# Gathers issued at most two pairs ahead of the sums that use them

## The diff under test

GpSimd waits, ahead of each pair of gathers from the third on, for the sum two pairs back: the pair with number p (counted over all routed rows) is issued when sum p - 2 has been made. The count of gathers and their data are as before. All entries of the table of ticks are laid out anew; shown here are the gathers, the sums, the loads and stores of the blocks and the outputs.

```diff
     TICK = dict(
-        load=(492, 522, 553, 585, 615, 650, 682, 715, 744, 781, 816, 848, 892, 928),
-        store=(583, 646, 648, 680, 713, 775, 812, 814, 846, 923, 926, 981, 1009, 1022),
-        out=(951, 1011, 1013, 1024, 1093, 1138, 1140, 1149),
+        load=(489, 520, 550, 582, 613, 645, 678, 710, 739, 781, 812, 851, 881, 918),
+        store=(580, 643, 676, 708, 733, 735, 772, 779, 849, 941, 945, 971, 991, 1011),
+        out=(770, 943, 1013, 1044, 1087, 1132, 1134, 1144),
...
-        gat=(835, 840, 845, 850, 855, 860, 865, 870, 875, 880, 885, 890, 895, 900, 905, 910, 915, 920, 925, 934, 939, 944,
-            949, 954, 1040, 1045, 1050, 1055, 1060, 1065, 1070, 1075, 1080, 1085, 1090, 1095, 1100, 1105, 1110, 1115),
+        gat=(797, 802, 807, 812, 817, 822, 850, 855, 860, 865, 876, 881, 887, 892, 919, 924, 935, 940, 945, 950, 958, 963,
+            973, 978, 1029, 1034, 1039, 1044, 1054, 1059, 1064, 1069, 1074, 1079, 1084, 1089, 1096, 1101, 1106, 1111),
...
-        comb=(872, 875, 877, 883, 928, 931, 934, 937, 943, 960, 963, 988, 1058, 1072, 1077, 1087, 1100, 1107, 1128, 1131),
+        comb=(815, 848, 851, 874, 885, 917, 933, 936, 957, 971, 991, 1038, 1052, 1057, 1071, 1081, 1095, 1101, 1123, 1126),
...
@@ in the loop over due("gat", t) of GpSimd @@
                         if m >= 2:
                             pool.wait_ge(s_o, m - 1)
+                    if i == 0 and n >= 4:
+
+                        pool.wait_ge(s_mix, n // 2 - 1)
                     g_.indirect_dma_start(out=yg[m % 2][:, j, i, :], out_offset=None, in_=y_slots[GROUP_OF[b]],
```

More of the change, by code:

```diff
@@ L98, in adaln_mlstm_moe_kernel @@
     TICK = dict(
-        load=(492, 522, 553, 585, 615, 650, 682, 715, 744, 781, 816, 848, 892, 928),
-        store=(583, 646, 648, 680, 713, 775, 812, 814, 846, 923, 926, 981, 1009, 1022),
-        out=(951, 1011, 1013, 1024, 1093, 1138, 1140, 1149),
-        n0p=(37, 63, 328),
+        load=(489, 520, 550, 582, 613, 645, 678, 710, 739, 781, 812, 851, 881, 918),
+        store=(580, 643, 676, 708, 733, 735, 772, 779, 849, 941, 945, 971, 991, 1011),
+        out=(770, 943, 1013, 1044, 1087, 1132, 1134, 1144),
@@ L103, in adaln_mlstm_moe_kernel @@
+        n0p=(37, 63, 266),
         rest=(82,),
[L104 to L107, removed]
-        gat=(835, 840, 845, 850, 855, 860, 865, 870, 875, 880, 885, 890, 895, 900, 905, 910, 915, 920, 925, 934, 939, 944,
-            949, 954, 1040, 1045, 1050, 1055, 1060, 1065, 1070, 1075, 1080, 1085, 1090, 1095, 1100, 1105, 1110, 1115),
@@ L110, in adaln_mlstm_moe_kernel @@
[L110 to L153, removed]
@@ L154, in adaln_mlstm_moe_kernel @@
-        list=(472, 688),
-        places=(645, 856),
-        comb=(872, 875, 877, 883, 928, 931, 934, 937, 943, 960, 963, 988, 1058, 1072, 1077, 1087, 1100, 1107, 1128, 1131),
-        yb=(580, 608, 641, 676, 709, 741, 778, 795, 832, 889, 923, 978, 1006, 1019),
+        rms=(78, 141, 214, 305, 389, 482, 585, 695),
+        rs1=(162, 250, 327, 399, 503, 608, 723, 898),
+        scat=(331, 336, 341, 346, 351, 356, 361, 366, 378, 383, 393, 403, 408, 413, 418, 423, 442, 447, 452, 457, 462, 467,
+            472, 477, 564, 569, 574, 579, 613, 618, 623, 628, 660, 665, 670, 675, 680, 685, 699, 727),
@@ new lines, in adaln_mlstm_moe_kernel @@
+        gat=(797, 802, 807, 812, 817, 822, 850, 855, 860, 865, 876, 881, 887, 892, 919, 924, 935, 940, 945, 950, 958, 963,
+            973, 978, 1029, 1034, 1039, 1044, 1054, 1059, 1064, 1069, 1074, 1079, 1084, 1089, 1096, 1101, 1106, 1111),
+        hid=(541, 547, 573, 580, 605, 611, 635, 644, 665, 671, 704, 710, 731, 737, 754, 760, 791, 802, 841, 847, 887, 893,
+            918, 924, 961, 970, 992, 998),
+        dh=(237, 245, 317, 327, 363, 419, 456, 502, 784, 808, 820, 857, 899, 911, 932, 954, 1010, 1019, 1037, 1051, 1065,
+            1079, 1093, 1108),
@@ new lines, in adaln_mlstm_moe_kernel @@
+        gTe=(207, 826, 1016),
+        acc0=(217, 838, 1026),
+        n0a=(45, 73, 79, 123, 290, 306, 448, 483),
+        hT=(57, 117, 185, 228, 356, 433, 553, 651),
+        sq=(59, 120, 188, 231, 368, 454, 557, 660),
+        q=(68, 133, 209, 296, 374, 489, 561, 677),
+        hga=(85, 151, 233, 314, 416, 491, 597, 718),
+        th=(88, 154, 252, 334, 424, 508, 626, 721),
+        E=(105, 109, 113, 116, 170, 174, 180, 183, 254, 257, 261, 267, 344, 347, 351, 354, 436, 440, 443, 446, 523, 527, 531,
+            534, 630, 654, 657, 663, 746, 750, 763, 766),
@@ new lines, in adaln_mlstm_moe_kernel @@
+        hhc=(143, 225, 303, 381, 479, 587, 701, 854),
+        h2T=(178, 264, 341, 413, 521, 623, 744, 967),
+        e2=(192, 333, 362, 482, 556, 717, 790, 1001),
+        h2k=(277, 359, 430, 536, 641),
+        gain_d=(62, 125, 177, 225),
+        hb=(532, 565, 595, 624, 653, 695, 722, 746, 774, 827, 872, 907, 942, 980),
+        n0s=(45, 50, 55, 119, 214, 229, 259),
+        n0m=(44, 72, 288),
+        k=(73, 136, 210, 301, 380, 476, 578, 682),
+        mse=(77, 140, 213, 304, 387, 479, 583, 694),
@@ new lines, in adaln_mlstm_moe_kernel @@
+        vz=(82, 145, 219, 310, 399, 486, 589, 706),
+        a=(91, 154, 237, 319, 409, 502, 614, 719),
+        scan=(97, 162, 242, 327, 415, 508, 619, 737),
+        far=(102, 167, 249, 336, 420, 517, 627, 742),
+        Pw=(111, 114, 116, 118, 175, 183, 185, 188, 266, 268, 271, 274, 348, 352, 354, 356, 443, 446, 448, 450, 535, 538,
+            540, 542, 645, 661, 664, 666, 751, 754, 767, 769),
+        den=(130, 204, 289, 368, 465, 554, 685, 830),
+        x1=(152, 235, 316, 389, 493, 598, 712, 888),
@@ new lines, in adaln_mlstm_moe_kernel @@
+        st1=(155, 238, 320, 392, 496, 601, 716, 891),
+        ag1=(159, 247, 324, 396, 500, 605, 720, 895),
+        xn1=(170, 254, 332, 405, 513, 615, 727, 903),
+        lgd=(187, 273, 351, 423, 531, 633, 770, 983),
+        mx=(189, 275, 357, 424, 543, 634, 771, 994),
+        ix=(192, 278, 360, 427, 546, 637, 779, 996),
+        oh=(195, 281, 363, 430, 549, 640, 782, 999),
+        g0=(196, 480, 552, 692, 761, 784, 792, 1002),
+        gates=(198, 817, 1005),
+        da=(284, 339, 383, 410, 433, 472, 503, 520, 841, 856, 881, 910, 929, 947, 976, 1011, 1033, 1047, 1062, 1076, 1090,
+            1104, 1118, 1132),
@@ L158, in adaln_mlstm_moe_kernel @@
+        pick=(295, 374, 438, 560, 656),
+        list=(451, 670),
+        places=(571, 697),
+        comb=(815, 848, 851, 874, 885, 917, 933, 936, 957, 971, 991, 1038, 1052, 1057, 1071, 1081, 1095, 1101, 1123, 1126),
+        yb=(569, 608, 630, 667, 703, 732, 758, 777, 846, 869, 915, 968, 988, 1008),
         fill=(),
         more_fill=(),
[L160 to L190, removed]
+        gain_p=(109, 160),
@@ new lines, in adaln_mlstm_moe_kernel @@
+        T=(528, 555, 587, 618, 650, 680, 717, 744, 768, 824, 859, 904, 936, 978),
+        up=(536, 540, 569, 572, 600, 603, 630, 637, 660, 663, 699, 704, 726, 730, 749, 757, 786, 797, 836, 840, 882, 886,
+            913, 916, 956, 960, 987, 990),
+        dn=(560, 564, 589, 596, 613, 622, 644, 654, 685, 692, 719, 723, 739, 753, 762, 766, 808, 812, 855, 864, 897, 900,
+            946, 963, 980, 983, 1000, 1003),
+        du=(232, 241, 249, 322, 331, 388, 439, 497, 779, 790, 815, 826, 875, 906, 927, 949, 1005, 1014, 1032, 1046, 1060,
+            1075, 1089, 1103),
@@ new lines, in adaln_mlstm_moe_kernel @@
+        dd=(261, 302, 349, 395, 420, 447, 478, 510, 801, 848, 868, 889, 920, 938, 967, 992, 1025, 1039, 1053, 1067, 1082,
+            1096, 1110, 1124),
+        gT=(202, 822, 1012),
+        b2p=(212, 833, 1021),
+        xT=(52, 99, 158, 225, 340, 414, 506, 648),
+        qk=(60, 129, 190, 285, 369, 465, 557, 668),
+        ms=(72, 135, 208, 294, 380, 471, 578, 688),
+        V=(67, 132, 205, 289, 373, 469, 576, 682),
+        V3=(75, 142, 215, 297, 394, 475, 586, 703),
+        S13=(77, 143, 217, 313, 403, 492, 607, 711),
@@ new lines, in adaln_mlstm_moe_kernel @@
+        F=(88, 151, 226, 316, 406, 495, 611, 715),
+        S0=(102, 168, 256, 342, 436, 529, 640, 745),
+        abc=(92, 156, 239, 321, 412, 504, 616, 734),
+        S2=(95, 166, 247, 329, 429, 508, 633, 736),
+        pv=(120, 193, 276, 358, 454, 543, 671, 770),
+        hgaT=(138, 220, 298, 376, 463, 582, 696, 844),
+        hhT=(140, 222, 300, 378, 476, 584, 698, 846),
+        proj=(147, 228, 309, 384, 485, 592, 708, 860),
+        x2T=(175, 259, 338, 410, 518, 620, 737, 934),
+        lg=(181, 268, 345, 416, 524, 626, 758, 974),
@@ L191, in adaln_mlstm_moe_kernel @@
+        h2=(274, 356, 427, 533, 635),
+        rank=(292, 367, 434, 553, 652),
+        cnt=(446, 667),
     )
```

## What the kernel has to compute

```python
h = _layernorm(x, axis=-1) * (1 + cb) + sb
logits = xf @ Wr + br                     # xf is h, one row for each token
topk_w, topk_idx = jax.lax.top_k(logits, 2)
topk_w = jax.nn.softmax(topk_w, axis=-1)
gate = jnp.sum(jax.nn.one_hot(topk_idx, 8, dtype=xf.dtype) * topk_w[..., None], axis=1)
hid = jax.nn.relu(jnp.einsum('th,ehf->etf', xf, W1) + b1[:, None, :])
y = jnp.einsum('etf,efh->eth', hid, W2) + b2[:, None, :]
x = x + gb * jnp.einsum('te,eth->th', gate, y)
```

## The kernel as it stood

| | before |
| --- | --- |
| time, median of 3 runs (lowest to highest) | 339.2 us (334.33 to 339.56) |
| time of the profiled execution | 337.06 us |
| its span | 335.3 us |
| TensorE matmul busy | 277.7 us (83%) |
| VectorE busy | 193.2 us (58%) |
| ScalarE busy | 135.1 us (40%) |
| GpSimd busy | 111.1 us (33%) |
| 40 gathers (L661), busy on GpSimd | 38.5 us, 963 ns each |
| 40 scatters (L647), busy on GpSimd | 39.5 us, 988 ns each |
| granted TensorE clock over the span | 0.936 |

### Profiler output for the unedited kernel

One profiled execution on the slowest core, in us unless ns is written; L12 is line 12 of the kernel. 1 busy time (PEld: TensorE's weight loads), 2 busy tenths in 40 slices (PEclk: granted clock), 3 DMA queues, 4 the chain that ended last, 5 costly groups with the idle time before them and its releaser, 6 DMA issues.

```text
span 335.3 us, 5644 instructions
## 1 busy us (share of the span) xinstructions
PE 277.7 (83%) x1761; PEld 227.6 (68%) x1761; DVE 193.2 (58%) x767; ACT 135.1 (40%) x321; POOL 111.1 (33%) x173
## 2 busy tenths in 40 slices
PE   2499889999959797899699399998449999994692
PEld 2376658778838676689599289886437878763462
DVE  3657678788637494867378157622225866522246
ACT  1356253642634650753274146453023452530230
POOL 8170201105745473104253510007733340277000
PEclk9999979999989997999799979999857999997698
DMA  3999999920110111556575454667431661511103
GB/s 102 260 283 284 285 283 284 288 60 2 40 33 16 39 41 56 210 208 218 186 251 199 140 186 154 214 232 262 147 116 55 229 204 32 158 52 50 47 2 94
DMA packets 63795, 50.32 MB, mean 150 GB/s; under 512 B 4819, under 2 KB 55414, under 8 KB 63766
## 3 DMA queue, kind: packets, MB, share of 16 engines
q1 hardware_dynamic: 60978, 44.59, 42.6%
q0 software_dynamic: 2624, 5.31, 5.5%
q10 hardware_dynamic: 164, 0.07, 0.1%
HBM read 11.50 MB, written 20.71 MB: 96 GB/s over the span
## 4 chain that ended last, share of the span: by engine, by line
PE 65%; another core or an unknown queue 12%; DVE 7%; issue 7%; ACT 2%; DMA 2%; POOL 2%; SPq 2%; DVEq 0%; ACTq 0%; POOLq 0%
PE bank L1218 12%; PE bank L1209 12%; PE bank L1183 7%; PE bank L1194 7%; PE bank L1143 5%; PE bank L1292 3%; PE bank L1317 3%; DMA x_all<-in_L_attn_x_dram 2%; PE bank L1245 2%; PE bank L1330 2%; PE bank L1249 2%; PE bank L1255 1%; PE bank L1172 1%; PE bank L1135 1%
## 5 line engine op out<-in xcount | busy, mean ns | idle before, releaser
L1218 PEld LDWEIGHTS bank<-w_all,hid_d 128*128 128x128 f32 x384 | 50.2, 208 | 17.9 <-issue 16.2
L1218 PE MATMUL bank<-w_all,hid_d 128*128 128x128 f32 x384 | 52.3, 293 | 10.0 <-issue 8.4
L661 POOL DMA_INDIRECT yg<-y_slots,y_slot x40 | 38.5, 963 | 62.5 <-DMA y_slots<-yb 42.9
L1050 DVE SCALAR_TENSOR_TENSOR acc<-bank,gates,acc 128x128 f32<-128x128 f32 x96 | 26.9, 344 | 49.2 <-remote 26.8
L1209 PE MATMUL bank<-h2d,w_all 128*128 128x512 f32 x96 | 48.9, 632 | 2.6 <-ACT hid_d L701 2.6
L647 POOL DMA_INDIRECT h_slots<-h2k,slot x40 | 39.5, 988 | 26.5 <-DVE slot L1076 15.6
L701 ACT ACTIVATE hid_d<-bank,w_all 128x512 f32<-128x512 f32 x48 | 31.9, 687 | 40.8 <-PE bank L1209 21.5
L690 ACT ACTIVATE hid<-bank,wl 128x128 f32<-128x128 f32 x108 | 30.0, 375 | 25.0 <-PE bank L1183 20.8
L1194 PE MATMUL bank<-wl,hid 128*128 128x128 f32 x216 | 30.1, 282 | 8.4 <-issue 8.4
L1194 PEld LDWEIGHTS bank<-wl,hid 128*128 128x128 f32 x216 | 27.5, 198 | 9.7 <-issue 9.7
L635 POOL TENSOR_TENSOR rms<-ms_eps,minus_half 128x4 f32<-128x4 f32 x8 | 8.2, 1028 | 69.4 <-DVE ms_eps L933 69.2
(11 more groups left out here) (201 smaller groups left out, 458.7 us busy)
## 6 DMA issues: line engine op xcount, KB each, us to landing
wl<-w_all SPq DMA_DIRECT2D x54, 321.0 KB
h_slots<-zeros SPq DMA_DIRECT2D x8, 832.0 KB, 8.7
h_slots<-zeros SPq DMA_DIRECT2D x8, 576.0 KB, 7.3
xl<-h_slots SPq DMA_DIRECT2D x54, 64.0 KB
y_slots<-yb SPq DMA_DIRECT2D x12, 256.0 KB
x_all<-in_L_attn_x_dram SPq DMA_DIRECT2D x8, 256.0 KB, 5.9
out_dram<-x_all SPq DMA_DIRECT2D x8, 256.0 KB, 2.7
w_all<-in_L_ffn_W_dram SPq DMA_DIRECT2D x1, 1024.0 KB, 7.7
```

Of the source, the lines that this page charges most:

```text
L661: g_.indirect_dma_start(out=yg[m % 2][:, j, i, :], out_offset=None, in_=y_slots[GROUP_OF[b]], in_offset=bass.IndirectOffsetOnAxis(y_slot[: ...
L1050: last = v.scalar_tensor_tensor(acc[:, j, :], dense_banks(b)[2][:, j * D:(j + 1) * D], gates[n // E % 2][:, j, e:e + 1], acc[:, j, :], ALU ...
L1218: last = t_.matmul(dense_banks(b)[2][:, j * D:(j + 1) * D], hid_d[n % 2][:, u, j * P:(j + 1) * P], w_all[:, e, at:at + D], start=u == 0, s ...
```

## A guess before measuring

The prediction took TensorE to bound the stretches of gathers, with stalls in the two trains of sixteen. From 339.2 us it took 18.6 us of idle TensorE and added 6 us of loss: 326.6 us, given as 327, range 317 to 338 us.

## Timing with the edit

Run time went down by 6.8%.

The changed kernel takes 311.2 us (median of 4 runs, 308.96 to 312.55) against 338.12 us of the kernel before (4 runs, 334.33 to 339.56): a ratio of 0.9321, with a 95% interval of 0.9246 to 0.9397. Some executions of a kernel are 1.5 to 3% longer than its fastest, at a lower granted clock; medians and ranges here are over all executions, ratios and intervals are without these, which makes the gain by the ratio 6.8%, or 23 us. The profiled execution took 311.64 us.

What follows compares the result with a forecast made beforehand.

Steps and rivals of the forecast that it cites:

- the long trains stall TensorE: In the two trains of sixteen gathers, TensorE idles 10.4 and 8.3 us; in trains of three and five, none.
- How they do it: Stalls begin after five or six gathers in a row, read as outstanding gathers in queues other engines' fetches or semaphore updates need.
- The 18.6 us: Idle TensorE in the two trains of sixteen gathers, 10.4 + 8.3 us, most of which the change should give back.
- The loss of 6 us: Allowance for held-back sums making GpSimd wait and some stall staying with four gathers outstanding: 6 us.
- a pace of 26 us: A row's train of eight gather pairs takes about 26 us, two pairs per 6.4 us, where it took 20 us.
- The strongest way to the other side: Stall belongs to each gather's issue, not the number outstanding; nothing returns, 342 us; slower by over 2% had 0.09.

## Looking back

### Why the prediction was wrong

The prediction was 327 us with a range of 317 to 338 us, and faster by over 2% at 0.66. The kernel got faster, to 311.2 us from 338.12: a gain of 27 us where 12 were forecast, and below the range. The sum was 339.2 - 18.6 + 6: the idle time of TensorE in the two long trains of gathers given back, 6 us lost to the slower pace. What failed is that it priced the wait alone and left the new order of work out (10 us beside the wait), counted idle time and not the slower matmuls (5.7 us), and added a loss that did not come.

**The main cause of the measured time.** TensorE stalls while GpSimd issues indirect DMAs in a long unbroken train, and the change breaks the trains. Two kernels that are the same up to the first gather (216.39 and 216.37 us) show it: with the new order and no wait, trains of 14, 10 and 16 gathers, 340.38 us; with the wait, trains of 2 to 8, 311.2 us. From there on the first takes 121.2 us of span and the second 93.4. Two small unneeded instructions on GpSimd (about 2 us) every four gathers in place of the wait gave 308.32 us, so it is the break that counts, not what is waited for. Ten gathers that nobody needs, added where TensorE was full, made it stand still and cost 8.2 us up to the next real gather; twelve power instructions that took as long in the same place left TensorE busy for 16.68 of 16.80 us, and the time, 313.71 us in a single run, 2.5 us above the median of the changed kernel.

**That the long trains stall TensorE: right.** The prediction had this from TensorE's idle time of 10.4 and 8.3 us in the two trains of sixteen, beside none in trains of three and five.

**How they do it: wrong.** The prediction read the stall as gathers outstanding, in queues that the other engines' fetches or signals need too. But by the trace's DMA packets each of the sixteen gathers of the second train had landed 1.2 to 1.3 us after its own issue had ended, the first (293.40 for 292.15) like the last (312.19 for 310.95), right through the stall; when one was issued, at most one other was still in flight. In the first train, beside the loads of blocks, it was 1.2 to 3.4 us. Three others were in flight there when the sixth was issued at 232.91, but from the seventh on at most one, while TensorE stood. So the stall lasts with nothing piled up. The packets that the profile calls instruction went through inside the trains, too: 0.95 us for the one at 237.58 and 0.39 us for the one at 298.76, where packets of the same two queues take 0.92 to 1.33 and, but for the shortest, 0.31 to 0.66 us over this trace. Nor were the other engines held up by anything of their own: only TensorE's signals came late, by up to 12.9 us (246.49 for 233.63, in the first train), and VectorE and ScalarE stood waiting for them. What the wait does in effect is to break the trains. It does not do so strictly: with the sums keeping up, eight gathers still went out in a row.

**The 18.6 us: too small a term, and the wrong measure.** The idle TensorE of two windows was taken for the whole price. The span fell by 25.5 us: 19.8 us of idle TensorE and 5.7 us by which the same 1761 matmuls took longer before (277.7 - 272.0), some issued one at a time in a stall, some while the granted clock averaged 0.74 to 0.86; which of the two counts for how much is not separated. In the prediction the second part was left out. In the new order without the wait, which has three long trains and not two, the wait is worth 27.8 us of span (337.6 - 309.8): 21.5 us of idle TensorE (59.3 - 37.8) and 6.3 us of slower matmuls (278.3 - 272.0).

**The new order of work: left out of the sum.** It was the largest step missed. By itself it brings nothing (340.38 us beside 335.59 us of the kernel before in the same comparison). With the wait it brings 10 us (321.65 us with the old order, 311.2 us with the new). For the wait alone the sum was near, 12.6 us for 13.9 measured, in part by luck, as its terms were off in both directions. One reason shows in the kernel with the old order and the wait: the later gathers come later, VectorE stands 3.49 us at a sum whose gather has not landed, the norm of the last row stands behind it, and TensorE is idle for 4.50 us. With pauses of 4 us in the old order such waits came to 33.5 us and ate the whole gain (336.25 us). The new order puts the sums where their data have come, and moves 63 matmuls from ahead of the first gather to behind it, where TensorE now has room. Another part lies ahead of all gathers, where GpSimd scatters the tokens: the kernel before and the one with the wait alone send eight scatters in a row from 181 or 182 us on, and TensorE then has a gap of 5.24 and 6.17 us. The new order sends them as six, one and one, and the gap is 1.03 us. TensorE's idle time up to the first gather is 32.4 and 31.4 us in the old order and 26.9 in the new, so the new order shortens a train there by itself.

**The loss of 6 us: did not come.** It was forecast from a pace of 26 us for the last eight pairs of gathers, where they had taken 20 us, and 26.1 us were measured. That the number fits is luck. The prediction let two pairs at a time go out every 6.4 us, and took 3.5 us from a pair's issue to its sum. By the packets the data had landed after 1.3 us of these; for the rest VectorE was at other work in its fixed order. In the changed kernel eight gathers went out in 9.8 us without a wait, and about half of the 6.3 us that were added is one wait at 295.58 (3.37 us), for a sum that VectorE made late because TensorE had stalled. The pace cost nothing at the end: from the first of those gathers to the end the kernel takes 35.6 us, where it took 44.1. The dense work of the last row and the stall had been longer than the gathers. Of the stall itself 3.90 us stayed in the chain, behind a train of eight that the wait did not break since the sums kept up.

**The strongest way to the other side: false.** It had each gather's issue as the cost, whatever the number in a row. The 40 gathers cost GpSimd 38.4 us as before (38.5), and the stall went.

So the measured gain of 27 us has two parts: 14 us of the wait alone, and about 10 us more of the order once the wait is there, which alone gives none. The 2.5 us that are left are the difference between the kernel before in the two comparisons (338.12 and 335.59 us).

### What to carry to other kernels

If GpSimd issues indirect DMAs in a long row while TensorE works, look at TensorE's gaps and at "remote" waits of the other engines in that stretch. Break the row, every two to four, with a wait for something that is wanted anyway or with an instruction of a microsecond or two, and then lay out the engines' order anew for the slower gathers: either step without the other gave half of the gain or none. To price a stall, take two runs or two stretches with the same work and compare their length, and not the idle time of one stretch, since matmuls in and after the stall are slower as well.

### What the runs showed of the hardware

- In these kernels an unbroken train of eight or more indirect DMAs at 1.25 us each stalls TensorE. The stall sets in some 4 to 8 us after the train's start (4 us into the eight scatters at 181.08 of the kernel before, 5.2 us into the ten added gathers) and ends 1.6 to 3.3 us after the last issue (220.01 for 218.45 behind the ten added gathers; 313.96 for 310.95 and 249.67 for 246.35 in the kernel before). Scatters do it as well as gathers: TensorE was busy for 8.11 of 14 us in the window of 180 to 194 us of the kernel before. A train of four is not always free: signals of TensorE came up to 3.6 us late behind one (at 160.40 us, behind four scatters, in the kernel with pauses in the old order). Whether plain DMAs that GpSimd issues do the same, no run here shows.
- The data path does not look full: in the train of eight scatters at 84.4 us of the kernel before each landed 0.93 us after its issue had ended, while the next one was being issued, and a signal of TensorE still came 4.9 us late (95.84).
- TensorE alone is stalled: no signal of another engine was over 0.8 us late in these stretches. The same time on GpSimd in power instructions does nothing to it (16.68 of 16.80 us busy).
- The Trainium skill, page "SBUF — State Buffer", section "SBUF: two separate sides", says that contention for SBUF on the engines' side is between VectorE and GpSimd alone, and that TensorE's accesses never wait on anyone. If a wait for SBUF were all that can hold TensorE, it would by that have gone on beside the added gathers; it was busy for 16.31 of 23.6 us. Whether what it waited for is SBUF or something else, no run here tells. What inside TensorE waits, and why trains and not single DMAs bring it about, stays open.
